# Attention scores of layer 1 formed by pairs of heads from stacked k and q blocks

### Which function is being tuned?

```python
xn = layer_norm(x, norm_w, norm_b)
q = (xn @ q_w + q_b).reshape(Bx, Tx, H, -1)
k = (xn @ k_w + k_b).reshape(Bx, Tx, H, -1)
att = jnp.einsum('bnhl,bmhl->bnmh', q, k)
att = att + (1.0 - mask) * -1000000.0
att = jax.nn.softmax(att, axis=2)
v = ((xn @ v_w + v_b) * src_mask[:, :, None]).reshape(Bx, Tx, H, -1)
y = jnp.einsum('bnmh,bmhl->bnhl', att, v).reshape(Bx, Tx, Dx)
h = layer_norm(y, sb_norm_w, sb_norm_b) * (1.0 + scale) + shift
return x + silu(h) @ out_w + out_b
```

### What does the change do?

q_wide is replaced by k_pair and q_pair. In k_pair a stationary block for two heads (64 rows) holds their upper k in its own 64 rows and their lower k in the other 64. In q_pair the first two parts hold the upper q of two heads twice, once for each half of the rows, in 256 columns; the third holds the lower q. The scores of two heads are then one product over 128 rows (upper q by both parts of k) and one over 64 rows (lower q by upper k), each of 256 columns. Two chunks are scored at once into two banks, one bank for each half of the rows, and the product with v follows per two chunks. SyncE issues four DMAs for k_pair and four for the lower q, and ScalarE eight for the upper q, for each pair of sequences. The ring load that followed the last embedding piece now comes after the first pair's DMAs.

```diff
-        q_wide = sb("q_wide", [P, 2, C, 2, HC, T], F32R)
+        q_pair = sb("q_pair", [P, 3, C, 2, 2, T], F32R)
+        k_pair = sb("k_pair", [P, 2, C, 2, T], F32R)
...
-            def spread_q(p):
+            def pair_k(p):
+                sp.wait_ge(khi_done, C * (p + 1))
+                sp.wait_ge(klo_done, C * (p + 1))
+                for g in range(2):
+                    own, other = slice(64 * g, 64 * g + 64), slice(64 - 64 * g, 128 - 64 * g)
+                    for rows_to, a in ((own, 0), (other, 1)):
+                        sp.dma_start(k_pair[rows_to, g].bitcast(F32).rearrange("p c s t -> p (c s t)"),
+                                     kT[own, a].bitcast(F32).rearrange("p c s t -> p (c s t)")).then_inc(k_pair_in, 16)
+            def pair_q_lower(p):
                 if p == 0:
-                    sp.wait_ge(wide_cleared, 3 * C)
+                    sp.wait_ge(wide_cleared, C + 6)
                 sp.wait_ge(qlo_done, C * (p + 1))
-                for j in range(HC):
-                    part = slice(DH * j, DH * j + DH)
-                    sp.dma_start(q_wide[part, :, :, :, j, :].bitcast(F32).rearrange("p a c s t -> p (a c s) t"),
-                                 qT[part].bitcast(F32).rearrange("p a c s t -> p (a c s) t")).then_inc(q_spread_in, 16)
+                for h in range(HC):
+                    part = slice(DH * h, DH * h + DH)
+                    sp.dma_start(q_pair[part, 2, :, :, h % 2, :].bitcast(F32).rearrange("p c s t -> p (c s) t"),
+                                 qT[part, 1].bitcast(F32).rearrange("p c s t -> p (c s) t")).then_inc(q_lower_in, 16)
...
-            for i in range(all_embedding - 3, all_embedding + 1):
+            for i in range(all_embedding - 3, all_embedding):
                 load(i)
-            spread_q(0)
+            pair_k(0)
+            pair_q_lower(0)
+            load(all_embedding)
             load(all_embedding + 1)
             spread_k(1)
-            spread_q(1)
+            pair_k(1)
+            pair_q_lower(1)
...
+            def pair_q_upper(p):
+                act.wait_ge(wide_cleared, C + 6)
+                act.wait_ge(qhi_done, C * (p + 1))
+                for h in range(HC):
+                    part = slice(DH * h, DH * h + DH)
+                    for block in (h, (h + 2) % HC):
+                        act.dma_start(q_pair[DH * block:DH * block + DH, h // 2, :, :, h % 2, :].bitcast(F32).rearrange("p c s t -> p (c s) t"),
+                                      qT[part, 0].bitcast(F32).rearrange("p c s t -> p (c s) t")).then_inc(q_upper_in, 16)
...
+            def clear_pair(i):
+                clear_wide(q_pair[:].rearrange("p g c s k t -> p (g c s k t)")[:, i * 2 * D:(i + 1) * 2 * D])
...
             q_upper(0, 1)
+            pair_q_upper(0)
...
             q_upper(1, 1)
+            pair_q_upper(1)
             for n in range(2 * C):
...
-            def scores(p, n):
-
-                s, c, bank = n // C, n % C, chunk_bank[n % 4]
-                if n == 0:
+            def scores(p, m):
+                s, c0 = m // 2, 2 * (m % 2)
+                banks = [chunk_bank[(2 * m + g) % 4] for g in range(2)]
+                if m == 0:
                     pe.wait_ge(shift_split, p + 1)
-                    pe.wait_ge(q_spread_in, 64 * (p + 1))
+                    pe.wait_ge(k_pair_in, 64 * (p + 1))
+                    pe.wait_ge(q_upper_in, 128 * (p + 1))
+                    pe.wait_ge(q_lower_in, 64 * (p + 1))
                     pe.wait_ge(pick_done, 2)
-                elif n >= 4:
-                    pe.wait_ge(exp_done, 8 * p + n - 3)
-                for k, (ks, qs) in enumerate(((0, 0), (0, 1), (1, 0))):
-                    nc.tensor.matmul(bank, kT[:, ks, c, s, :], q_wide[:, qs, c, s].rearrange("p h t -> p (h t)"),
-                                     start=(k == 0), stop=False)
-                for h in range(HC):
-                    r = s * H + c * HC + h
-                    last = nc.tensor.matmul(bank[:, h * T:(h + 1) * T], pick[:, r:r + 1].broadcast_to([P, T]), shift_rows[:],
-                                            start=False, stop=(h == HC - 1))
-                last.then_inc(score_done, 1)
-
-            def times_v(p, n):
-
-                s, c = n // C, n % C
-                if n == 0:
+                elif m >= 2:
+                    pe.wait_ge(exp_done, 8 * p + 2 * m - 2)
+                for j in range(2):
+                    c = c0 + j
+                    outs = [bank[:, 2 * j * T:2 * (j + 1) * T] for bank in banks]
+                    for g in range(2):
+                        nc.tensor.matmul(outs[g], k_pair[:, g, c, s, :], q_pair[:, g, c, s].rearrange("p k t -> p (k t)"),
+                                         start=True, stop=False)
+                    for g in range(2):
+                        half = slice(64 * g, 64 * g + 64)
+                        nc.tensor.matmul(outs[g], k_pair[half, g, c, s, :], q_pair[half, 2, c, s].rearrange("p k t -> p (k t)"),
+                                         start=False, stop=False)
+                    for g in range(2):
+                        for k in range(2):
+                            r = s * H + c * HC + 2 * g + k
+                            last = nc.tensor.matmul(outs[g][:, k * T:(k + 1) * T], pick[:, r:r + 1].broadcast_to([P, T]), shift_rows[:],
+                                                    start=False, stop=(k == 1))
+                        if j == 1:
+                            last.then_inc(score_done, 1)
+            def times_v(p, m):
+                s, b = m // 2, m % 2
+                if m == 0:
                     pe.wait_ge(hot_set, 2)
                     pe.wait_ge(v_masked, 2 * p + 1)
                     if p == 0:
                         x_read(UNITS - 1)
                     else:
                         pe.wait_ge(z_done, 2 * (UNITS - 1))
-                if n == C:
+                if m == 2:
                     pe.wait_ge(v_masked, 2 * p + 2)
                     pe.wait_ge(y_read, 4 + 2 * p)
-                pe.wait_ge(exp_done, 8 * p + n + 1)
-                bank, k = half_bank(s, c // 2), c % 2
-                for h in range(HC):
-                    rows_of_h = slice(h * DH, (h + 1) * DH)
-                    nc.tensor.matmul(bank[rows_of_h, k * T:(k + 1) * T], v1[:, s, c * HC + h, :], prob[:, n % 4, h, :],
-                                     start=True, stop=True)
-                if k == 1:
-                    for j in range(2):
-                        for h in range(HC):
-                            rows_of_h = slice(h * DH, (h + 1) * DH)
-                            last = nc.tensor.matmul(bank[rows_of_h, 2 * T:3 * T], one_hot[:, DH - j:2 * DH - j], prob[:, (n + j - 1) % 4, h, :],
-                                                    start=(j == 0), stop=(j == 1))
-                    last.then_inc(pv_done, 1)
+                pe.wait_ge(exp_done, 8 * p + 2 * m + 2)
+                def prob_of(j, h):
+                    return prob[:, (2 * m + h // 2) % 4, 2 * j + h % 2, :]
+                bank = half_bank(s, b)
+                for j in range(2):
+                    for h in range(HC):
+                        nc.tensor.matmul(bank[h * DH:(h + 1) * DH, j * T:(j + 1) * T], v1[:, s, (2 * b + j) * HC + h, :], prob_of(j, h),
+                                         start=True, stop=True)
+                for j in range(2):
+                    for h in range(HC):
+                        last = nc.tensor.matmul(bank[h * DH:(h + 1) * DH, 2 * T:3 * T], one_hot[:, DH - j:2 * DH - j], prob_of(j, h),
+                                                start=(j == 0), stop=(j == 1))
+                last.then_inc(pv_done, 1)
...
-            for n in range(2 * C):
-                scores(0, n)
-                if n >= 3 and n % 2:
-                    times_v(0, n - 3)
-                    times_v(0, n - 2)
+            for m in range(C):
+                scores(0, m)
+                if m >= 1:
+                    times_v(0, m - 1)
             turn_back(2, 0)
-            times_v(0, 2 * C - 2)
-            times_v(0, 2 * C - 1)
+            times_v(0, C - 1)
...
```

More of the change, by code:

```diff
@@ L270, in build @@
         ring_in = [sem(f"ring_in{r}") for r in range(RING)]
-        (cols_in, rows_in, mask_cols_in, mask_row_in, wide_in, k_spread_in, q_spread_in, stored) = [
-            sem(n) for n in "cols_in rows_in mask_cols_in mask_row_in wide_in k_spread_in q_spread_in stored".split()]
+        (cols_in, rows_in, mask_cols_in, mask_row_in, wide_in, k_spread_in, k_pair_in, q_upper_in, q_lower_in, stored) = [
+            sem(n) for n in "cols_in rows_in mask_cols_in mask_row_in wide_in k_spread_in k_pair_in q_upper_in q_lower_in stored".split()]
         (zeroed, ident_done, ones_done, consts_done, attn_cleared, rows_cleared, rows_step, offsets_formed, rows_done, mask_rows_done, valid_done,
@@ L625, in k_upper @@
                 need(act, k_spread_in, 64 * p)
+                need(act, k_pair_in, 64 * p)
```

(27 more changed lines are left out.)

### What does the profiler show before the change?

One profiled execution on the slowest core, in us unless ns is written; L12 is line 12 of the kernel. 1 busy time (PEld: TensorE's weight loads), 2 busy tenths in 40 slices (PEclk: granted clock), 3 DMA queues, 4 the chain that ended last, 5 costly groups with the idle time before them and its releaser, 6 DMA issues.

```text
span 176.5 us, 3967 instructions; the slowest of 8 cores (176.4 to 177.4 us)
## 1 busy us (share of the span) xinstructions
PE 167.8 (95%) x1256; PEld 135.1 (77%) x1256; DVE 122.5 (69%) x277; ACT 88.2 (50%) x140; POOL 61.5 (35%) x99
## 2 busy tenths in 40 slices
PE   5989999999999998999999999999999989999792
PEld 5989756869977886899586687768998766678571
DVE  5779898992889987898696497404343688326791
ACT  4789928369275547923550134582344007842440
POOL 6400298930689253252702222050127602001100
PEclk9999999999999999999999999999999999999999
DMA  4899987867334500529994920000031740000014
GB/s 125 241 310 325 270 280 266 258 207 234 129 126 161 190 0 6 229 56 329 261 309 92 195 80 4 0 4 0 4 88 31 154 86 4 0 6 2 0 59 178
DMA packets 12622, 23.39 MB, mean 132 GB/s; under 512 B 1205, under 2 KB 7349, under 8 KB 12602
## 3 DMA queue, kind: packets, MB, share of 16 engines
q1 hardware_dynamic: 12024, 22.04, 41.1%
q10 hardware_dynamic: 578, 1.10, 1.7%
HBM read 18.94 MB, written 1.05 MB: 113 GB/s over the span
## 4 chain that ended last, share of the span: by engine, by line
PE 83%; DVE 6%; issue 5%; ACT 3%; POOL 1%; ACTq 0%; DVEq 0%; POOLq 0%
PE bank_a L869 7%; PE bank_a L827 5%; PE bank_b L869 5%; PE bank_b L1034 4%; PE bank_a L798 4%; PE bank_a L1123 4%; PE bank_b L1123 4%; PE bank_t L1055 3%; PE bank_b L827 3%; PE bank_a L832 3%; PE bank_y L1034 2%; PE bank_b L1039 2%; PE bank_t L827 2%; PE bank_y L1001 2%; PE bank_a L890 2%
## 5 line engine op out<-in xcount | busy, mean ns | idle before, releaser
L436 POOL TENSOR_TENSOR w_lo<-raw,w_hi 128x512 fp32r<-128x512 f32 x18 | 24.4, 1377 | 37.4 <-ACT w_hi L519 23.3
L519 ACT CAST w_hi<-raw 128x1024 fp32r<-128x1024 f32 x16 | 16.1, 1042 | 3.3 <-PE bank_a L881 3.3
L869 PE MATMUL bank_a<-xT_hi,w_hi 128*128 128x256 f32 x48 | 12.5, 294 | 0.2 <-issue 0.2
L638 ACT ACTIVATE prob<-bank_a,score_off 128x512 f32<-128x512 f32 x8 | 5.4, 686 | 14.0 <-PE bank_a L1127 14.0
L869 PE MATMUL bank_a<-xT_hi,w_lo 128*128 128x256 f32 x48 | 12.0, 283 | 0.0
L407 POOL TENSOR_TENSOR y_rstd<-y_moments,eps 128x1 f32<-128x1 f32 x8 | 1.5, 189 | 28.6 <-DVE y_moments L1451 28.6
L442 POOL TENSOR_TENSOR v<-v,cols_sb 128x512 f32<-128x512 f32 x4 | 4.2, 1041 | 20.7 <-DVE v L1381 20.7
L798 PE MATMUL bank_a<-ident 128*128 128x128 f32 x56 | 9.2, 340 | 1.9 <-POOL ident L452 1.9
L422 POOL TENSOR_TENSOR res<-res,wide_rows 128x512 f32<-128x512 f32 x8 | 10.5, 1338 | 0.0
L1438 DVE RECIPROCAL y_sum<-bank_y 128x16 f32<-128x16 f32 (+1 forms) x5 | 1.2, 232 | 13.3 <-PE bank_y L1164 13.3
L798 PEld LDWEIGHTS bank_a<-ident 128*128 128x128 f32 x56 | 8.9, 253 | 1.9 <-issue 1.9
(11 more groups left out here) (256 smaller groups left out, 482.1 us busy)
## 6 DMA issues: line engine op xcount, KB each, us to landing
raw<-stream SPq DMA_DIRECT2D x32, 512.0 KB, 5.7
q_wide<-qT SPq DMA_DIRECT2D x8, 256.0 KB, 5.3
wide_rows<-wide ACTq DMA_DIRECT2D x2, 512.0 KB, 5.2
k_wide<-kT SPq DMA_DIRECT2D x8, 128.0 KB, 2.8
out<-res SPq DMA_DIRECT2D x4, 256.0 KB, 2.1
res<-x SPq DMA_DIRECT2D x2, 256.0 KB, 3.2
res<-x SPq DMA_DIRECT2D x1, 512.0 KB, 11.3
cols_sb<-cols ACTq DMA_DIRECT2D x1, 46.0 KB, 7.4
```

Of the source, the lines that this page charges most:

```text
L436: nc.gpsimd.tensor_tensor(out=w_lo[:, m, 2 * h + j], in0=raw[:, slot_of(i), j * D:(j + 1) * D], in1=w_hi[:, m, 2 * h + j].bitcast(F32), op ...
L519: nc.scalar.copy(w_hi[:, m, 2 * h:2 * h + 2].rearrange("p c d -> p (c d)"), raw[:, slot_of(i)]).then_inc(w_upper, 1)
L869: return nc.tensor.matmul(out, w[:, m, c, f * P:(f + 1) * P], x[:, c].rearrange("p s t -> p (s t)"), start=start, stop=stop)
```

### How long did it take before?

| what | value |
|---|---|
| time, median of three runs | 179.38 us |
| time of the profiled execution | 180.38 us |
| its span, cores 0 to 7 | 176.4 to 177.4 us |
| granted TensorE clock, share of full speed | 0.998 to 1.0 |
| busy share of the span: TensorE, VectorE, ScalarE, GpSimd | 95%, 69%, 50%, 35% |
| chain that ended last, share of TensorE, VectorE, ScalarE | 83%, 6%, 3% |
| DMA bytes, mean rate over the span | 23.39 MB, 132 GB/s |
| exponential of one chunk on ScalarE (128 x 512) | 686 ns |
| a scores pass, first record to end (128 x 512 columns) | 388 to 505 ns |

### What did the forecast say?

The prediction took TensorE to bound the kernel where the change acts. From 179.4 us it took 4.3 for the products and added 0.7 for exponentials and 0.5 for crowding: near 176.3 us, range 174.5 to 178.6 us.

### What happened to the run time?

The kernel now needs 6.3% more time.

The changed kernel takes 191.21 us, median of nine runs (189.84 to 196.88), against 179.82 us for the kernel before in ten runs: a ratio of 1.063 (95% interval 1.060 to 1.066). It is 6.3% slower.

A forecast was written before the change was run, and what follows sets the result against it.

The forecast's parts named there:

- What bounds the stage: From 88 to 142 us and again through the second pair's scores, the chain of waits is almost wholly TensorE's products.
- The products: Scores passes: three of 512 columns become four of 256 at 0.12 us each; 0.75 to 0.48 us a chunk, 4.3 us saved.
- The second pair's transfers: Before the second pair's scores: ScalarE's eight issues at 0.63 us from 135.8 us land at 143.0 to 145.5, ahead of 146.28.
- The allowance of 0.5 us for crowding: At the second pair's transfers, with transfers growing from 1 to 2.5 MB a pair: 0.5 us added.
- The allowance of 0.7 us for the exponentials: Waits from a pair's later first exponential and ScalarE's tanh and casts between the second pair's exponentials: 0.7 us added.
- The strongest way to slower: Issues at 1.1 us land 2.7 us late, row-group and format changes cost 3.2, exponentials 0.7: 181.7 us; slower overall 0.08.

### Why was the prediction wrong?

The prediction was 176.3 us; the kernel takes 191.21 us. The main cause is that TensorE stands idle for the transfers into q_pair before each pair's scores and then works at half clock: with those transfers left out alone the kernel took 179.19 us, 12 us less.

The step that failed is the overlap of these transfers with other work. The prediction let the second pair's land just in time, put nothing down for the first pair's, and allowed 0.5 us for crowding. In place of the 0.5 us the runs showed 4.45 us of waiting and 7.1 us of products at half clock on the slowest core. A second term was too large: the gain from the products, 4.3 us, was 1.0 us.

On the slowest core the span grew by 10.6 us, from 177.4 us (core 7 before) to 188.0 us (core 4 with the change). Its parts in us, against the kernel before and the one without the transfers into q_pair:

| part | first pair | second pair |
|---|---|---|
| more idle time before the scores | 2.70 | 1.75 |
| scores to the next stage, with the change | 16.82 | 16.12 |
| the same without q_pair transfers | 12.54 | 13.27 |
| the same before the change | 13.03 | 13.73 |

The scores run from 112.19 to 129.01 us and from 154.52 to 170.64 us with the change, from 109.49 to 122.52 us and from 146.28 to 160.01 us before it, and from 109.91 to 122.45 us and from 146.19 to 159.46 us without the transfers. The lines of the chain before are these (L1123 are the scores passes of a chunk, L869 and L1011 the next stages; 114.41 and 115.56 us are used further on):

```profile
109.49 0.69 PE bank_a L1123 x3
...
114.41 0.90 PE bank_a L1123 x3
...
115.56 0.75 PE bank_a L1123 x3
...
122.52 3.06 PE bank_a L869 x24
...
146.28 0.94 PE bank_a L1123 x3
...
160.01 0.93 PE bank_a L1011 x4
```

Idle time is 2.70 + 1.75 = 4.45 us, half clock (16.82 - 12.54) + (16.12 - 13.27) = 7.1 us, and the products give back (13.03 - 12.54) + (13.73 - 13.27) = 0.95 us: 10.6 us in all.

- **What bounds the stage: TensorE's products.** Right for the kernel before, and each microsecond of waiting did reach the end whole. With the change it no longer holds ahead of the scores: there the chain goes through ScalarE's issues and the landing of q_pair, from 93.83 to 111.84 us and from 142.37 to 154.17 us.
- **The products: 0.27 us a chunk (four heads of one sequence), 4.3 us in all, from four passes of 0.12 us.** Wrong in size: 0.06 us a chunk, 1.0 us in all. The projection passes that gave the 0.12 us follow others of the same shape and format. Here each group stands between bf16 products: at full clock two full-row passes (128 rows) take 0.29 us, two half-row ones (64 rows) 0.31, and the bf16 products behind them 0.33 instead of 0.24 us. Most of the miss is in the half-row form: with the transfers left out and the half-row passes taken over all 128 rows, a chunk fell from 0.93 to 0.77 us, where 0.72 was reckoned, and the kernel from 179.19 to 176.74 us. The kernel before already showed such a price: the first scores chunk after the 32-column products with v took 0.90 us where the next took 0.75. Two half-row passes take 0.38 us together and 0.38 us each, so they do run side by side, and on the chain the pair costs 0.08 us more than two full-row passes and the products behind it 0.09 us more. The Trainium skill, TensorEngine Tiling (Array Packing), Key Properties, says that changing the tiling mode drains the engine and that different tiles can work in parallel. The traces agree on the second; that a drain is what costs the 0.08 and 0.09 us is not shown.
- **The second pair's transfers: eight issues at 0.63 us, last issue 4.4 us after the first, landing just in time.** This step failed. The 0.63 us was the pace of the four copies of 128 KB for the rough scores (k_wide), with no other queue beside them. It was 1.07 us, the last issue went out 7.9 us after the first, and the landing came 11.8 us after it where TensorE was ready at 10.15. The time from the last issue to landing, 3.9 us, lay within the 2.8 to 5.3 us that were reckoned. Without the lower q, which SyncE issues at the same time, it was 0.82 us and nothing was waited for: eight issues took 6.4 to 6.6 us over the cores in place of 8.2 to 8.6. The Trainium skill, DMA: Bandwidth & Descriptors, "Issuing engines are not separate DMA queues", says that transfers started by several engines run on the same 16 DMA engines and interleave there. The times with and without the second queue fit that; that the shared engines set the pace is not shown, as without the transfers into k_pair the issues took 8.2 to 8.4 us with these engines at a share of 0.45 to 0.87.
- **The first pair's transfers.** They were left out of the sum, and they made the larger wait, up to 3.50 us. They share the DMA engines with the weight stream: the engines were at a share of 1.04 to 1.18 from 94 to 109 us, and the last transfer landed 10.7 us after its issue. Leaving out transfers shortened this wait each time: to 1.04 us or less without those into k_pair, to nothing without those of the lower q or the second copy of the upper q. The pace of issuing is not what set it: without the lower q the issues took up to 9.4 us there, and no core waited.
- **The allowance of 0.5 us for crowding.** Wrong not only in size but in kind: it priced a wait at its length. What was missing is the clock. After waits of 2.63 us and more in the first pair, and after the second pair's 2.0 to 2.4 us on seven of eight cores, the granted clock fell to 0.50, which is 1.2 GHz, and the scores, already late, ran at half speed for some 6 to 10 us on the slowest core. With identity products that kept TensorE busy through the same waits (187.05 and 188.37 us) it stayed at 0.997 or more on every core, and with the waits cut to at most 1.34 us, in the profiled execution without the k_pair transfers, at 0.995 or more. The Trainium skill, TensorE: Matmul & The Clock Gate, Part 1, describes a gate that halves the clock of an idle engine. The trace of the slowest core agrees, 1.00 ahead of the first wait and 0.50 behind it.
- **The allowance of 0.7 us for the exponentials.** Not needed: without the transfers into q_pair no exponential delayed TensorE.
- **The strongest way to slower, 181.7 us.** It named late landing and nearly the measured pace (1.1 us an issue), the pace partly by luck: it came from transfers of 256 KB with no second queue beside them, where these are of 128 KB with one. Without the clock it reached only a fifth of the loss (2.3 of 11.4 us).

What stays open: why one core kept its clock through a wait of 2.04 us when seven lost it at 1.99 to 2.40 us; what sets ScalarE's 0.82 us an issue when no lower q is issued beside it; and whether the half-row passes are dear by the change of shape or by weight loads that are no longer hidden (in the timeline the loads of two half-row products start with the products, those of full-row ones 0.12 us ahead). None of these was tried.

### What carries over to other kernels?

A wait on a busy TensorE is not priced by its length alone: 4.45 us of waiting here cost 7.1 us more in clock. So before data is copied into a better layout, count the issues, the other queue that issues beside them and the stream they share engines with, for each place the copies are made, and leave them a margin of microseconds. Here a price for a narrow pass, 0.12 us, held only among passes of its own shape and format; take it from a row where the shape changes as often as it will in the new code.

### What did the hardware show that I had not expected?

- Half-row products on the two halves do run side by side (two of 380 ns in 0.38 us), and are still dearer here than full-row ones of the same columns (two in 0.31 against 0.23 us on the chain), and the bf16 products behind them cost 0.09 us more.
- With the k_pair transfers left out, ScalarE's eight issues took 8.4 us although the DMA engines stood at a share of 0.45 to 0.87: the pace of issuing is not set by full engines alone.
- Cores of one execution differ by 10 us in span (177.3 and 188.0). The fast one waited for transfers before the second pair alone (2.04 us) and kept its clock; the slow one waited 2.69 and 1.99 us, lost its clock behind both, and its 4.45 us of added idle time came to 11.6 us in all.
